# Gate rows of three stored experts by DMA, gates transposed one layer sooner, key chunks queued behind the first row

### What does this kernel compute?

```python
x2 = _layernorm(src, ln2_g, ln2_b)
sel = jax.nn.sigmoid(x2 @ sel_w)                       # 512 x 32
scores, idx = jax.lax.top_k(sel, 4)
gate = (jax.nn.one_hot(idx, 32, dtype=sel.dtype) * scores[..., None]).sum(-2)
h = jax.nn.relu(jnp.einsum('bsd,edh->bseh', x2, keys))
moe_out = jnp.einsum('bseh,ehd,bse->bsd', h, values, gate)
return src + moe_out
...
x = x + s * _silu(ffn)                                 # s: main attention
```

### What was edited?

It has three parts. `GATES_AT` goes from 6 to 5 and the first gate row from behind hidden layer 10 to behind hidden layer 9, with five rows ahead of the outputs instead of four. `PICKED = 7`: the rows of experts 7, 8 and 9 are no longer picked by a matmul but read back from DRAM with a broadcast of 256 KB each, issued between the first three of the two-expert broadcasts into rooms of their own; each of the three shares one semaphore and waits for the one before. On the queue of SyncE, `own_weights(1)` and the chunks 0 to 2 move: chunk 0 from front step 4 to 11, the weights from front step 6 to behind the moves of score step 0, chunks 1 and 2 from front step 11 to score steps 4 and 5. A semaphore between the two halves of the transposed gates is replaced by VectorE's own chain.

```diff
--- before.py
+++ after.py
@@ -50,8 +50,9 @@
 
 STORED = 10
 HELD = 24
-GATES_AT = 6
-ROWS_AHEAD = 4
+PICKED = 7
+GATES_AT = 5
+ROWS_AHEAD = 5
 FUSE_LAG = 1
 HIDDEN_LAG = 2
 HIGH_AHEAD = 3
@@ -265,8 +266,8 @@
                  "mmax_done mrow_done mmaxT_ps mmaxT_done mainrow_in mscore_ps "
                  "mexp_done mpv_done rmain_done main_done "
                  "attnT_ps attnT_ready wo_ps bstats bmv bvar brstd z2_ready z2T_ps x2T_ready x2_hi_done "
-                 "x2_lo_done logit_ps esel_done dve_chain gate_ready gateT_ps gateT_hi gateT_done hid_ps "
-                 "relu_done gsel_ps stored_gated fused_gated hid_hi_done hid_lo_done held_hi_done held_lo_done "
+                 "x2_lo_done logit_ps esel_done dve_chain gate_ready gateT_ps gateT_done hid_ps "
+                 "relu_done gsel_ps stored_gated fused_gated stored_sent hid_hi_done hid_lo_done held_hi_done held_lo_done "
                  "gate_rows_done gate_spilled "
                  "moe_done moe_kept moe_early moe_late moeT_early moeT_ready moeTT_ps final_ready "
                  "tanh_done scaled scaled_v multiplied result stored").split()
@@ -429,8 +430,12 @@
 
             return hidden_slot[e % len(hidden_slot)]
 
+        stored_room = (k_a[:, 2 * QH - 1, :].bitcast(F32), k_b[:, 2 * QH - 1, :].bitcast(F32), turn_q[:, 3, :].bitcast(F32))
+
         def sent(e):
 
+            if e < STORED:
+                return stored_room[e - PICKED], (s["stored_sent"], 16 * (e - PICKED + 1))
             n = (e - STORED) // SENT
             at = n % len(sent_room)
             return sent_room[at][:, (e - STORED) % SENT, :], (s_sent[at], 16 * (n // len(sent_room) + 1))
@@ -566,18 +571,17 @@
 
             for m in front_steps:
                 moves(m - LEAD)
-                if m == 6:
-                    own_weights(1)
                 if m == 10:
                     quad_rows(1)
-                if m == 4:
+                if m == 11:
                     chunk(0)
-                if m == 11:
-                    for c in range(1, STAGE):
-                        chunk(c)
             for q in range(NQ):
                 for n in range(TICKS):
                     moves(TICKS * q + n)
+                    if q == 0 and n == 0:
+                        own_weights(1)
+                    if q == 0 and n in (4, 5):
+                        chunk(n - 3)
                     if q == NQ - 1 and n == MAIN_ROW + 2:
 
                         eng.wait_ge(s["mmaxT_done"], 1)
@@ -599,6 +603,11 @@
                 if n >= len(sent_room):
                     eng.wait_ge(s["fused_gated"], SENT * (n - len(sent_room) + 1))
                 eng.dma_start(sent_room[at], spill_gate[e:e + SENT, :].partition_broadcast(P)).then_inc(s_sent[at], 16)
+                if n < STORED - PICKED:
+                    one = PICKED + n
+                    if n:
+                        eng.wait_ge(s["stored_sent"], 16 * n)
+                    eng.dma_start(stored_room[n], spill_gate[one, :].partition_broadcast(P)).then_inc(s["stored_sent"], 16)
 
 
             for n, t in enumerate(range(T - 2, -1, -2)):
@@ -974,11 +983,12 @@
                         i = tr(mis[0:E, t * P:(t + 1) * P], gate[:, t, :], ident)
                     i.then_inc(s["gateT_ps"], 1)
                 hidden(k)
-                if k == STORED:
+                row = k + ROWS_AHEAD - STORED - 4
+                if row == 0:
                     wait("pick_done", 1)
                     wait("gateT_done", 1)
-                if k >= STORED:
-                    gate_row(k - STORED)
+                if row >= 0:
+                    gate_row(row)
                 if k == 1:
 
                     logits()
@@ -987,7 +997,7 @@
                     hidden_low(1)
                     main_attend(3)
             for t in range(HELD):
-                if t + ROWS_AHEAD < STORED:
+                if t + ROWS_AHEAD < PICKED:
                     gate_row(t + ROWS_AHEAD)
                 expert_out(t)
                 if hidden_at(t) is not None:
@@ -1200,15 +1210,19 @@
                 eng.scalar_tensor_tensor(smain[:, t, :], ps_guard[:, t // 2, o:o + P], rmain[:, t:t + 1],
                                          out_bias[:, :], ALU.mult, ALU.add).then_inc(s["main_done"], 1)
             wait("gate_rows_done", 1)
-            eng.tensor_copy(gateT[0:E], gate_rows).then_inc(s["gateT_hi"], 1)
-            wait("gateT_hi", 1)
+            chain(eng.tensor_copy(gateT[0:E], gate_rows))
             eng.tensor_tensor(gateT[E:2 * E], gate_rows, gateT[0:E].bitcast(F32), ALU.subtract)\
                 .then_inc(s["gateT_done"], 1)
 
             def stored(e):
                 wait("relu_done", e + 1)
-                wait("gsel_ps", e + 1)
-                eng.tensor_tensor(hidden_of(e), ps_guard[:, e % 2, :], hidden_of(e), ALU.mult)\
+                if e < PICKED:
+                    wait("gsel_ps", e + 1)
+                    gates = ps_guard[:, e % 2, :]
+                else:
+                    gates, here = sent(e)
+                    eng.wait_ge(*here)
+                eng.tensor_tensor(hidden_of(e), gates, hidden_of(e), ALU.mult)\
                     .then_inc(s["stored_gated"], 1)
 
             def fused(e):
```

### What does the profiler show before the change?

How to read it: one execution, slowest core, us unless ns; L and a number is a source line. 1 busy time by engine, 2 the same in 40 slices (tenths; PEclk the granted TensorE clock), 3 DMA queues, 4 the chain that set the end, 5 groups by cost and what they waited for, 6 DMA issues and landing times.

```text
span 165.7 us, 2465 instructions; the slowest of 8 cores (162.7 to 165.7 us)
## 1 busy us (share of the span) xinstructions
PE 156.4 (94%) x783; PEld 108.1 (65%) x783; DVE 119.2 (72%) x238; ACT 102.9 (62%) x196; POOL 101.1 (61%) x90
## 2 busy tenths in 40 slices
PE   6999998699999999999999999999998999999980
PEld 2447774576474756468465637888876888888970
DVE  4539999699596987979682872567467875699153
ACT  3086989598477895778585963536955391486021
POOL 5694767389878775699930330250059999997021
PEclk9999999999999999999999999999999999999999
DMA  5993451623230300313120244000048969000001
GB/s 115 261 277 126 126 163 47 105 75 91 64 103 17 115 0 6 112 25 95 64 91 1 74 122 129 0 0 4 18 96 333 358 246 319 40 4 0 0 0 65
DMA packets 7765, 16.10 MB, mean 97 GB/s; under 512 B 1156, under 2 KB 2632, under 8 KB 7752
## 3 DMA queue, kind: packets, MB, share of 16 engines
q1 hardware_dynamic: 7176, 14.76, 29.6%
q10 hardware_dynamic: 576, 1.18, 2.3%
HBM read 13.58 MB, written 0.85 MB: 87 GB/s over the span
## 4 chain that ended last, share of the span: by engine, by line
PE 85%; DMA 8%; DVE 2%; ACT 2%; issue 1%; POOL 1%; DVEq 0%
PE ps_acc L762 9%; PE ps_score L748 9%; PE ps_score L749 8%; PE ps_guard L704 5%; DMA k_b<-spill_gate 4%; PE ps_turn L704 4%; PE ps_acc L660 3%; PE ps_acc L968 3%; PE ps_acc L965 3%; PE ps_acc L966 3%; DMA u_b<-rowmaxT 2%; PE ps_turn L689 2%; PE ps_guard L886 2%; PE ps_turn L942 2%; PE ps_score L942 2%; PE ps_score L948 2%
## 5 line engine op out<-in xcount | busy, mean ns | idle before, releaser
L1088 DVE TENSOR_REDUCE rowmax<-ps_guard 128x1 f32<-128x512 f32 x34 | 22.8, 683 | 8.5 <-PE ps_guard L704 8.4
L1519 POOL TENSOR_TENSOR u_b<-rot_a,u_a 78x512 fp32r<-78x512 f32 x16 | 20.9, 1304 | 12.4 <-ACT u_a L1333 12.2
L748 PE MATMUL ps_score<-u_a,k_a 128*128 128x512 f32 x56 | 23.0, 411 | 2.0 <-DMA u_b<-rowmaxT 2.0
L1507 POOL TENSOR_TENSOR rot_a<-rot_a,rot_b 128x512 f32<-128x512 f32 x16 | 20.5, 1281 | 5.0 <-DVE rot_b L1084 4.8
L1572 POOL TENSOR_TENSOR u_b<-prob,u_a 128x512 fp32r<-128x512 f32 x12 | 15.2, 1295 | 12.1 <-ACT u_a L1458 12.1
L749 PE MATMUL ps_score<-u_b,k_b 107*128 107x512 f32 x56 | 22.1, 395 | 0.0
L1088 DVE TENSOR_REDUCE rowmax<-ps_turn 128x1 f32<-128x512 f32 x30 | 19.9, 683 | 1.2 <-PE ps_turn L704 1.1
L1404 ACT ACTIVATE prob<-ps_score 128x512 f32<-128x512 f32 x28 | 16.5, 597 | 6.3 <-PE ps_score L749 5.8
L1404 ACT ACTIVATE over_vals<-ps_score 128x512 f32<-128x512 f32 x24 | 14.0, 594 | 7.2 <-PE ps_score L749 7.2
L762 PE MATMUL ps_acc<-prob,vhead 128*32 128x512 f32 x64 | 16.5, 604 | 0.0
L748 PEld LDWEIGHTS ps_score<-u_a,k_a 128*128 128x128 f32 x56 | 10.5, 188 | 8.6 <-issue 4.5
(11 more groups left out here) (268 smaller groups left out, 404.6 us busy)
## 6 DMA issues: line engine op xcount, KB each, us to landing
k_b<-spill_gate SPq DMA_DIRECT2D x6, 512.0 KB, 6.6
k_a<-spill_gate SPq DMA_DIRECT2D x5, 512.0 KB, 9.2
stage<-in_keys SPq DMA_DIRECT2D x8, 256.0 KB, 3.1
stage<-in_values SPq DMA_DIRECT2D x8, 256.0 KB, 2.9
u_b<-u_a SPq DMA_DIRECT2D x8, 112.0 KB
prob<-in_main SPq DMA_DIRECT2D x1, 643.0 KB, 10.2
tables_pack<-in_tables ACTq DMA_DIRECT2D x1, 512.0 KB, 10.3
spill_k<-u_b SPq DMA_DIRECT2D x2, 256.0 KB, 2.2
```

Source lines behind the costliest of these rows:

```text
L748: mm(o, k_a[:, slot(h), keys_at], u_a[:, slot(h), :], start=True, stop=False)
L1088: eng.tensor_reduce(rowmax[:, n // TICKS, n % TICKS:n % TICKS + 1], work["guard", n][0], X, ALU.max)\
L1507: eng.tensor_tensor(rot_a[:, h % 2, :], rot_a[:, h % 2, :], rot_b[:, h % 2, :], ALU.add)\
L1519: eng.tensor_tensor(u_b[0:D, slot(h), :], rot_a[0:D, h % 2, :], u_a[0:D, slot(h), :].bitcast(F32), ALU.subtract).then_inc(s["u_lo_done"], 1)
```

### What were the times without the change?

| | |
|---|---|
| median of 3 executions (us) | 166.49 |
| lowest, highest (us) | 165.99, 169.1 |
| the profiled execution (us) | 167.47 |
| its span on the slowest core, core 2 (us) | 165.7 |
| spans of the other cores (us) | 162.7 to 164.2 |
| TensorE matmul, busy on core 2 (us, share) | 156.4 (94%) |
| VectorE | 119.2 (72%) |
| ScalarE | 102.9 (62%) |
| GpSimd | 101.1 (61%) |
| granted TensorE clock, mean by core | 0.991 to 1.0 |

### What was predicted before the run?

TensorE was taken to bound the kernel, busy for 156.4 of 165.7 us. The sum was 166.5 + 2.5 (TensorE's wait) - 0.6 (front) = 168.4 us, range 165.0 to 170.6.

### Did it help?

New time over old: 1.061, so slower.

The changed kernel took 176.97 us (median of four executions, 175.28 to 191.43; the highest is a disturbed one and is left out of the ratio) against 166.51 us before: a ratio of 1.061 with a 95% interval of 1.056 to 1.066, so about 10 us slower. The profiled execution took 177.15 us; its slowest core was core 6 with a span of 175.4 us.

A forecast was written before the change was run, and what follows sets the result against it.

The forecast's parts named there:

- the chain from a late third row to a late expert 13: Expert outputs: row 9 lands near 133; VectorE gates expert 9 first, so expert 13 starts near 133.7, 3.2 us late.
- TensorE's wait: Expert outputs: TensorE has about 0.7 us in hand, then waits for the bank, losing 2.5 us.
- the landings: Queue of gate rows: rows 7, 8 and 9 land in a row, 6 us then 4 each, 14 in all.
- The price of 4 us: Queue of gate rows: landing time estimated for each row by DMA after the first.
- Nothing behind the pause gave the loss back: After TensorE's wait: the 2.5 us lost is not given back, since matmuls fill the rest.
- The 0.7 us for the earlier gates: Gates turned ahead of layer 5 instead of 6: first picked row near 119.5 instead of 120.20, about 0.7 us sooner.
- The 0.6 us of gain: Near the start: moved chunks and weights may shorten the 2.0 us wait for the first maxima row; 0.6 us counted.
- The way to the other side: Strongest opposing case: rows land in about 3.3 us, in time, the front wait goes entirely: 163.8 us.

### Why was the prediction wrong?

The forecast was 168.4 us, slower by about 2; the change took 176.97, slower by about 10. The direction held, and so did the chain from a late third row to a late expert 13 and a waiting TensorE. The size didn't: where the sum had 2.5 us for TensorE's wait, hidden layer 17, which needs the PSUM bank that expert 13 frees, began 7.3 us late (139.14 against 131.88 us), and slow matmuls behind it took 2.4 us more.

**The main cause.** Three gate rows came by DMA, each issued when the one before had landed, and landed 0.73, 2.44 and 5.16 us after VectorE had come to them; VectorE works in order, so the hidden layers' PSUM banks came free late and TensorE stood still. With all ten rows picked by matmuls and the rest of the change kept, the kernel took 166.15 us, a ratio of 1.0005 to before: nothing else in the change costs anything like it. A gating takes longer where its row lies in SBUF (1.22 and 1.11 us for the first two rows, 0.69 from PSUM), but here that time lay ahead of the 5.16 us of waiting for the third, so it didn't move expert 13.

**The step that failed first: the landings.** The prediction took 6 us for the first row's landing and 4 for each other, 14 in all, and so had the fused gating of expert 13, which stands behind the third row, 3.2 us late. The chain of waits has 8.01, 4.24 and 6.85 us, 19.1 in all, and expert 13 was 7.9 us late (138.40 against 130.46 on core 2 before; 9.6 against 128.78 on the same core). The first goes out 0.4 us behind a 512 KB broadcast, the third at 130.85 us between one sent at 126.95 and three more from 131.21 on; only the second took about what was assumed. The price of 4 us leaned on the plain 256 KB loads of keys (3.1 us), which run earlier, when no broadcast of gates is under way. The trace before had dearer ones: four loads of 256 KB at the kernel's start, sent among others, took 5.0 to 10.4 us. And for a wide broadcast the prediction took 6.6 us, the median of six of them; the other five have 9.2 on the same page.

**The step that was missing: the clock.** The prediction counted TensorE's pause alone and put nothing down for the matmuls behind it. TensorE paused 2.59 and 4.36 us with six matmuls between. The granted clock was 0.50, the lower of its two levels (1.2 GHz of 2.4), from 134 to 144 us, and twelve matmuls behind the pause took 5.13 us instead of 2.7. The trace gives 2.4 us for it. With matmuls that nobody reads put into the two pauses the clock stayed at 1.00 and the kernel took 174.4 us, 1.8 us less by the ratios and 2.6 by the medians, while the wait for the row stayed at 5.0 us. The Trainium skill, in TensorE: Matmul & The Clock Gate, section Part 1: The HAM clock gate, says that "the default state is throttled, and activity releases the throttle"; the trace agrees: 0.50 behind the pauses, 0.98 again from 144 us on, after matmuls had run without a pause since 139.14.

**Where half of it went otherwise than thought.** The prediction put the delay down to three landings one after another. With that wait taken out (a semaphore to each row) the kernel still took 171.66 us, a ratio of 1.036: the wait carries about 4.2 of the 10 us, and some 6 remain, because the rows took 6.6 to 12.2 us to land even when none waited for another, and TensorE still paused for 2.1 us or more in one piece on four of the eight cores. Nor is a row harmless that comes in time: with a single row by DMA the kernel was 1.2% slower, and on its slowest core in the trace VectorE waited 1.87 us not for the row but for the wide broadcast behind it. Two rows by DMA cost 3.0%, three 6.1%: the first pushes the broadcasts back, each further one is later still. How far the rest is shared between the bytes added and the order of issue wasn't separated. The change also moved a need forward: with five rows ahead, VectorE gates expert 9 before expert 13, where before it came after (129.78 against 128.78 us on core 6). With all rows picked that order cost nothing; what the old order would have saved with rows by DMA, no run shows.

**What held, and what was worth nothing.** Nothing behind the pause gave the loss back: matmuls fill the rest, and the 7.3 us of hidden layer 17 reached the end whole. The 0.7 us for the earlier gates doesn't show in the change: its first picked row came 0.3 us sooner on average over the eight cores, and on core 6 no sooner at all (119.10 against 119.12 us). With all rows picked, the earlier gates and the new front together made no difference (1.0005), and the front alone was 0.3% slower, so the earlier gates may be worth some 0.4 us, an estimate from two ratios whose intervals touch; what the three matmuls saved are worth was not run by itself. The 0.6 us of gain counted for the new order of transfers near the start didn't come: that part alone took 166.5 us, a ratio of 1.003 (1.0015 to 1.0044). The wait of 2.0 us for the first row of score maxima in the profile before was seen on one core of one execution, and no run shows that the median contained it.

**The way to the other side** needed rows that land in 3.3 us each; on the slowest core of the changed kernel none landed in under 4.2, and on its quickest, core 3, they took 6.8, 3.3 and 4.7.

### What carries over to other kernels?

Before work is moved from an engine to a DMA, hold the landing time of the same kind of transfer, behind the ones that it will share the queue with, against the moment when an in-order engine comes to the data: three matmuls of 0.23 us were traded for three landings of 4 to 8 us, and the time rose by 10. A pause of the engine that bounds the kernel is to be priced with the slower matmuls behind it; here 2.4 us on top of 7.3. A wait that only one core shows in one profile is no saving to count on, and later moments of that core may come late by it: moments before and after are to be compared on the same core, or over all of them.

### What did the runs show of the hardware?

VectorE's multiplication by a gate row takes 0.69 us when the row lies in PSUM. With the row in SBUF, both inputs lie there, and it took 1.15 us with one row by DMA and 0.85 with two, while GpSimd was at work; in the changed kernel the third such instruction took 0.69 us at 137.79 us, when GpSimd stood still (its own instructions there end at 134.07 and begin again at 139.22). The Trainium skill, in SBUF — State Buffer, section SBUF: two separate sides, says that VectorE with two SBUF inputs and a GpSimd instruction that reads SBUF hold a shared pair of ports in turn, each for the whole instruction. The traces agree with that: with a semaphore to each row, core 0 has one such multiplication that began 0.09 us ahead of a GpSimd instruction and took 0.69 us, while the GpSimd instruction took 1.76 instead of 1.3; the next began behind one of GpSimd and took 1.75 us itself. No run varied it by itself.

A broadcast of one gate row over 128 partitions (256 KB) took 3.3 us (the second of three in the changed kernel, core 3) to 12.2 us (the second of three with no wait between them, core 2) to land; the plain loads of the same size that bring the keys took 3.1 and 3.2 us in the median.
